# Layout of the second layer's queries: tile, batch, row in place of row, batch, with new instruction orders

## The chip, the cores and the metric

One Trainium2 chip, eight cores, one program on each. The batch of 64 sequences is cut into eight, so each core works on its own 8 sequences and there is no traffic between cores. The time is the device time of the slowest core, in microseconds (us). TensorE multiplies matrices, VectorE (DVE), ScalarE (ACT) and GpSimd (POOL) work on elements, and SyncE (SP) issues all DMAs.

## The reference, cut to what matters

Two layers follow each other on the same sequences: 128 query rows, 77 context rows, width 128, 16 heads of 64.

```python
# layer 0: cross attention with rotary positions, then a gated MLP
q, k, v = rope(h @ Wq), rope(kv @ Wk), kv @ Wv            # 4 key heads, shared by 16
x = x + softmax(q k^T / 8 + mask) v @ Wo
x = x + (silu(n(x) @ Wgate) * (n(x) @ Wup)) @ Wdown
# layer 1: attention with relative positions, then an MLP
q, k, v, r = x Wq, ctx Wk, ctx Wv, pos Wr
ac = (q + content_bias) k^T
bd = rel_shift((q + position_bias) r^T)                   # row i takes columns shifted by i
ef = where(segment, (q + segment_bias) e1, (q + segment_bias) e0)
x1 = layernorm(softmax((ac + bd + ef) / 8) v @ Wo + x)
out = layernorm(relu(x1 @ W1 + b1) @ W2 + b2 + x1)
```

## The kernel before, in words

A core holds 8 sequences ("batches" below, b or f = 0 to 7). They run through layer 0 one behind the other in a software pipeline. Layer 1 follows, and its first steps lie beside the last ones of layer 0. The score block of a batch is 128 rows x (16 heads x 77) and goes through PSUM and the tile `P` in two halves of 8 heads.

The change touches the path of the layer 1 queries:

- `project_q1(b, k, bank)` on TensorE (L433) makes 4 blocks of 128 x 128 of batch b: the transposed queries, two heads to a block, 128 query rows along the free dimension.
- `evict_q1(b, k, bank)` on VectorE (L1643) adds the content bias and writes these 128 x 512 values to `QT1`. There are two such tiles: `QT1a` for batches 0 to 3 and `QT1b` for batches 4 to 7. Within one the order is [8 blocks, 128 rows, 4 batches], so that one batch is every fourth element.
- `gather_queries(f, k)` on ScalarE (L1121) copies one batch's 128 x 512 values out of `QT1` to the contiguous `QC`, which `scores1` (L465) uses.
- `positions(n, banks)` on TensorE (L444) multiplies a "tile" of 32 rows of all 4 batches, which stand side by side (128 columns), with the relative keys `RB` of the 108 shifts that these rows need. There are 2 groups of batches x 4 tiles x 2 halves of heads, n = 0 to 15.
- `evict_positions` on ScalarE (L1107) and VectorE (L1650) copy the products to `ev`, which has two buffers, used in turn by tiles. `store_positions(group, tile)` on SP (L233) writes a buffer to the DRAM scratch `bd_scratch` with one DMA for each batch, 4 per tile. A buffer is written again only when the stores of the tile two before have landed. `load_positions` (L241) reads a batch back with a row pitch that makes the shift, once all four tiles of its group are stored. POOL adds a mask (L2126), and `add_positions` on VectorE (L1656) adds the result to `T`.

There is no scheduler at run time. Each engine's instruction order is written out by hand as a list of calls, in one block for each engine, with semaphores for what has to be waited for and some further waits that only hold an engine's queue back. An engine executes its list strictly in order, so a call whose input is late holds up everything behind it. Such a list is what the change lays anew for TensorE, VectorE, ScalarE and GpSimd. SP's list stays.

At the start, SP issues the loads of all weights one behind the other. `scaled_down` (L1602) and `scaled_gate_and_up` (L1606) multiply the MLP weights of layer 0 in place once the group "mlp0" has landed.

## Time and profile before

| | |
|---|---|
| median of 3 runs | 304.11 us (303.08 to 305.09) |
| the profiled execution's own time | 304.46 us |
| its span on the slowest core, core 4 | 302.7 us |
| spans of the other cores | 299.9 to 300.9 us |
| busy on core 4: TensorE, VectorE, ScalarE, GpSimd | 270.4, 225.5, 215.8, 116.9 us |

The device time is 1.8 us above the span of the slowest core. "Busy" counts matmuls with their pipelined ends, so TensorE's 89% is an upper figure. The chain of work that ended last is followed back from the last instruction to what released it; a step in it lengthens the run unless something else is almost as late.

### The profile page before, as it was taken

The numbers are of one execution on the slowest core, as the hardware profiler recorded it, in microseconds if no ns is written. First come the engines' busy times: TensorE is split into PE (matmuls) and PEld (weight loads), VectorE is DVE, ScalarE is ACT, GpSimd is POOL, SyncE is SP. The second block draws the span as 40 slices with busy tenths as digits, with TensorE's granted clock in tenths as the row PEclk, the third lists the DMA queues.
The fourth block names the chain that finished last, engine by engine and source line by source line (L and its number), as shares of the span: only waits on it lengthen the run. The fifth ranks groups of instructions, "written<-read, shape, count | busy, mean of one in ns | idle before, by whom it ended". The sixth has DMA issues, their size and how long they took to land.

```text
span 302.7 us, 6499 instructions; the slowest of 8 cores (299.9 to 302.7 us)
## 1 busy us (share of the span) xinstructions
PE 270.4 (89%) x2432; PEld 225.6 (75%) x2432; DVE 225.5 (74%) x431; ACT 215.8 (71%) x582; POOL 116.9 (39%) x115
## 2 busy tenths in 40 slices
PE   0599998989999999999989999999989989899882
PEld 0377685676968677786888898878968978788772
DVE  2667966779688977789675799697657887897834
ACT  3357779778966677595566358988798997798931
POOL 0443314636343514752304371261352544354021
PEclk9955999999999999999999999999999999999999
DMA  6999010110004600000566120335360312000000
GB/s 140 284 303 265 14 29 2 45 30 1 2 10 152 194 7 14 10 3 9 208 251 225 44 95 0 117 144 212 119 230 2 126 39 85 4 20 0 2 8 27
DMA packets 14934, 26.24 MB, mean 87 GB/s; under 512 B 5507, under 2 KB 10680, under 8 KB 14776
## 3 DMA queue, kind: packets, MB, share of 16 engines
q1 hardware_dynamic: 14904, 25.84, 25.7%
q8 instruction: 19, 0.31, 0.4%
q14 instruction: 11, 0.09, 0.1%
HBM read 16.54 MB, written 9.29 MB: 85 GB/s over the span
## 4 chain that ended last, share of the span: by engine, by line
PE 55%; ACT 20%; DVE 14%; issue 6%; POOL 2%; DMA 1%; SPq 1%; POOLq 0%; DVEq 0%; ACTq 0%
ACT P L1056 9%; PE ps L380 6%; PE ps L395 5%; PE ps L465 4%; PE ps L373 4%; PE ps L433 4%; PE ps L387 4%; PE ps L480 4%; PE ps L444 3%; PE ps L364 3%; ACT QC L1121 3%; ACT QE L1063 3%; PE ps L85 2%; DVE RS L1517 2%; PE ps L423 2%
## 5 line engine op out<-in xcount | busy, mean ns | idle before, releaser
L1056 ACT ACTIVATE P<-P,MX 128x77 f32<-128x77 f32 x256 | 68.3, 354 | 3.4 <-DVE MX L1512 3.1
L1016 ACT COPY PT<-ps 77x512 f32<-77x512 f32 x64 | 35.8, 589 | 15.7 <-PE ps L380 15.6
L380 PE MATMUL ps<-ident,P 128*77 128x128 f32 x256 | 36.8, 277 | 5.8 <-DVE P L1524 5.8
L1517 DVE TENSOR_REDUCE RS<-P 128x8 f32<-128x616 f32 x32 | 25.4, 792 | 16.9 <-ACT P L1056 16.6
L380 PEld LDWEIGHTS ps<-ident,P 128*77 128x77 f32 x256 | 29.1, 148 | 11.8 <-DVE P L1524 8.6
L395 PE MATMUL ps<-wo,AT 128*128 128x128 f32 x256 | 34.2, 278 | 0.0
L395 PEld LDWEIGHTS ps<-wo,AT 128*128 128x128 f32 x256 | 31.6, 192 | 1.8 <-issue 0.3
L2066 POOL TENSOR_TENSOR T<-QE,rope_q 128x1024 f32<-128x1024 f32 x7 | 17.3, 2477 | 34.4 <-ACT QE L1063 34.4
L2120 POOL TENSOR_TENSOR T<-segf,DS 128x1232 f32<-128x1232 f32 x8 | 19.9, 2487 | 26.6 <-DVE DS L1669 25.2
L1524 DVE TENSOR_TENSOR P<-P,RS 128x616 f32<-128x616 f32 x32 | 26.2, 818 | 0.8
L1512 DVE TENSOR_REDUCE MX<-P 128x8 f32<-128x616 f32 x32 | 25.4, 794 | 0.9
L2130 POOL TENSOR_TENSOR rs<-ve,halfneg 128x1 f32<-128x1 f32 x16 | 9.0, 562 | 38.0 <-DVE ve L1694 35.6
L1020 ACT COPY AT<-ps 128x512 f32<-128x512 f32 x32 | 18.7, 588 | 5.7 <-PE ps L480 3.9
L2126 POOL TENSOR_TENSOR BD<-BD,WM 128x1232 f32<-128x1232 f32 x8 | 20.8, 2598 | 2.0 <-DMA BD<-bd_scratch 2.0
L1506 DVE TENSOR_TENSOR P<-ps,MK 128x616 f32<-128x616 f32 x16 | 12.8, 799 | 10.3 <-PE ps L373 9.9
L373 PE MATMUL ps<-KT,QT 64*128 64x77 f32 x256 | 19.3, 296 | 0.2 <-ACT QT L1033 0.2
L373 PEld LDWEIGHTS ps<-KT,QT 64*128 64x128 f32 x256 | 17.1, 204 | 3.0 <-issue 1.9
L465 PE MATMUL ps<-KT,QC 64*128 64x77 f32 x256 | 17.8, 279 | 1.3 <-ACT PT L1016 1.0
L465 PEld LDWEIGHTS ps<-KT,QC 64*128 64x128 f32 x256 | 15.5, 187 | 3.6 <-ACT PT L1016 1.5
L1662 DVE TENSOR_TENSOR P<-ps,T 128x616 f32<-128x616 f32 x16 | 12.8, 798 | 7.2 <-PE ps L465 7.1
L2077 POOL TENSOR_TENSOR KA<-KS,rope_k 77x256 f32<-77x256 f32 x8 | 8.3, 1038 | 25.1 <-ACT VA L1069 25.1
L387 PE MATMUL ps<-PT,VA 77*64 77x512 f32 x64 | 17.1, 615 | 0.1
(153 smaller groups left out, 634.8 us busy)
## 6 DMA issues: line engine op xcount, KB each, us to landing
bd_scratch<-ev SPq DMA_DIRECT2D x32, 216.0 KB, 2.3
BD<-bd_scratch SPq DMA_DIRECT2D x8, 848.5 KB, 4.9
w_scratch<-BD SPq DMA_DIRECT2D x1, 1648.0 KB, 5.9
wo<-in_wo_dram SPq DMA_DIRECT2D x2, 512.0 KB, 7.3
WM<-w_scratch SPq DMA_DIRECT2D x1, 616.0 KB, 5.5
P<-in_wq_dram SPq DMA_DIRECT2D x2, 256.0 KB, 3.9
XT<-in_xT_dram SPq DMA_DIRECT2D x8, 64.0 KB
XC<-in_x_dram SPq DMA_DIRECT2D x8, 64.0 KB
```

Source lines behind the costliest of these rows:

```text
L373: mm = nc.tensor.matmul(ps[:, S_BANKS[2 * k + u], i * C:(i + 1) * C], QT0[half(u), 4 * k + i, :], KT0[half(u), k, :], start=True, stop=True)
L380: mm = nc.tensor.transpose(ps[0:C, S_BANKS[n], (slot % 4) * S:(slot % 4 + 1) * S], P[:, slot, :], ident[:, :])
L387: mm = nc.tensor.matmul(ps[half(u), k, :], VA0[m % 2][:, 2 * k + u, :], PT[:, 8 * k + 4 * u:8 * k + 4 * u + 4, :], start=True, stop=True)
L395: mm = nc.tensor.matmul(ps[:, 5 if s is a else 4, 0:H], AT[:, c, :], (wo0 if s is a else t["wo1"])[:, c, :], start=(c == 0), stop=(c == CC ...
L465: mm = nc.tensor.matmul(ps[:, S_BANKS[2 * k + u], i * C:(i + 1) * C], QC[f % 2][half(u), 4 * k + i, :], KT1[half(u), 4 * k + i, f % KB, :] ...
L1016: nc.scalar.copy(PT[:, 4 * n:4 * n + 4, :], ps[0:C, S_BANKS[n], :].rearrange("c (n q) -> c n q", n=4)).then_inc(s["pt_out"], 1)
L1056: last = nc.scalar.activation(P[:, n, :], P[:, n, :], ACT.Exp, bias=MX[:, n:n + 1])
L1512: nc.vector.tensor_reduce(MX[:, 8 * k:8 * k + 8], P[:, 8 * k:8 * k + 8, :], AX.X, ALU.max, negate=True).then_inc(s["s_max"], 1)
L1517: nc.vector.tensor_reduce(RS[:, h], P[:, h, :], AX.X, ALU.add).then_inc(s["sum_ready"], 1)
L1524: nc.vector.tensor_tensor(P[:, h, :], P[:, h, :], bcast_last(RS[:, h], C), ALU.mult).then_inc(s["p_normed"], 1)
L2120: nc.gpsimd.tensor_tensor(T[:, :, :], bcast_mid(seg[:, :], NH), bcast_last(DS[:, :], C), ALU.mult).then_inc(e["t_seg"], 1)
L2126: nc.gpsimd.tensor_tensor(BD[f % 2][:, :, 0:C], BD[f % 2][:, :, 0:C], WM[:, :, :], ALU.add).then_inc(e["bd_masked"], 1)
```

## The change

The layout of `QT1` becomes [8 blocks, 4 tiles, 4 batches, 32 rows]. A tile of 32 rows of 4 batches is still 128 neighbouring elements, now batch by batch. A batch is 4 runs of 32 neighbours in each block. `evict_q1` and `gather_queries` follow with 4-dimensional access patterns. The 128 output rows of `positions` come batch by batch too, so the DMA of batch k reads partitions 32k to 32k + 31 of `ev` where it read every fourth one. Numbers and sizes of all instructions and DMAs stay.

```diff
-        QT1 = [sb("QT1a", [128, CC, S, GB]), QT1b[:, :].rearrange("p (c q b) -> p c q b", c=CC, b=GB)]
+        QT1 = [x[:, :].rearrange("p (c t b s) -> p c t b s", c=CC, t=TILES, b=GB) for x in (sb("QT1a", [128, CC * GB * S]), QT1b)]
...
-                                 ev[tile % 2][k:128:GB, :, :].rearrange("s n c -> s (n c)")).then_inc(stored[tile % 2], 16)
+                                 ev[tile % 2][GS * k:GS * (k + 1), :, :].rearrange("s n c -> s (n c)")).then_inc(stored[tile % 2], 16)
...
-                                              QT1[group][half(u), 4 * k + i, GS * tile:GS * (tile + 1), :].rearrange("p s b -> p (s b)"),
+                                              QT1[group][half(u), 4 * k + i, tile, :, :].rearrange("p b s -> p (b s)"),
...
-                nc.scalar.copy(QC[f % 2][:, 4 * k:4 * k + 4, :], QT1[f // GB][:, 4 * k:4 * k + 4, :, f % GB]).then_inc(e["qc_out"], 1)
+                nc.scalar.copy(QC[f % 2][:, 4 * k:4 * k + 4, :].rearrange("p c (t s) -> p c t s", t=TILES), QT1[f // GB][:, 4 * k:4 * k + 4, :, f % GB, :]).then_inc(e["qc_out"], 1)
...
-                nc.vector.tensor_tensor(QT1[b // GB][:, 4 * k:4 * k + 4, :, b % GB], ps[:, bank, :].rearrange("p (n q) -> p n q", n=4),
-                                        bcast_last(cbs[:, 4 * k:4 * k + 4], S), ALU.add).then_inc(e["q_out"], 1)
+                nc.vector.tensor_tensor(QT1[b // GB][:, 4 * k:4 * k + 4, :, b % GB, :], ps[:, bank, :].rearrange("p (n t s) -> p n t s", n=4, t=TILES),
+                                        cbs[:, 4 * k:4 * k + 4].unsqueeze(2).unsqueeze(3).to_broadcast([128, 4, TILES, GS]), ALU.add).then_inc(e["q_out"], 1)
...
+            gather_queries(7, 0)
             evict_attn(4, 0, e)
```

The last line stands for the orders: several hundred calls in four engines' lists keep their number and take another place. Two places are shown. In both files an "order" row is one group of equal instructions; line numbers after the first few hundred differ by 5.

VectorE at the start, before: from the last half of the query weights (`wq_low`) over the rotary step of batch 0 (`T`, `QB`) to the first mask of the scores (`P<-ps,MK`).

```order
L1577 SCALAR_TENSOR_TENSOR wq_low<-P,lns,wq_high 128x512
L1594 TENSOR_SCALAR rope_q<-rope_q 128x128
L1537 TENSOR_TENSOR T<-QE,rope_q 128x1024
L1577 SCALAR_TENSOR_TENSOR wkv_low<-AT,lns,wkv_high 128x512
L1531 TENSOR_TENSOR QB<-QE,rope_q 128x16x32
L1532 TENSOR_TENSOR QB<-QE,rope_q 128x16x32
L1543 TENSOR_TENSOR T<-T,QB 128x1024
L1569 TENSOR_TENSOR sq<-XC 128x256
```

The same place of the changed kernel:

```order
L1582 SCALAR_TENSOR_TENSOR wq_low<-P,lns,wq_high 128x512
L1599 TENSOR_SCALAR rope_q<-rope_q 128x128
L1582 SCALAR_TENSOR_TENSOR wkv_low<-AT,lns,wkv_high 128x512
L1536 TENSOR_TENSOR QB<-QE,rope_q 128x16x32
L1537 TENSOR_TENSOR QB<-QE,rope_q 128x16x32
L1542 TENSOR_TENSOR T<-QE,rope_q 128x1024
L1548 TENSOR_TENSOR T<-T,QB 128x1024
L1607 TENSOR_SCALAR wd<-wd 128x512
L1639 TENSOR_SCALAR RB<-ps,small 128x204 x2
L1611 TENSOR_SCALAR wgu<-wgu,lns 128x1024
```

The key and value weights (`wkv_low`) moved ahead of the rotary step, and the scaling of the MLP weights (`wd`, `wgu`), which stood behind the first softmax and in the third batch, moved to right behind it.

ScalarE in layer 1 around batches 3 to 5, before, where `gather_queries` is `QC<-QT1`, `evict_keys` is `KT<-ps`, `exps` is `P<-P,MX`, `evict_probs` is `PT<-ps` and `evict_attn` is `AT<-ps`:

```order
L1121 COPY QC<-QT1a 128x512
L1121 COPY QC<-QT1b 128x512
L1020 COPY AT<-ps 128x512
L1075 COPY KT<-ps 128x2x154 x2
L1056 ACTIVATE P<-P,MX 128x77 x4
L1020 COPY AT<-ps 128x512
L1137 COPY QB<-ps 77x512
L1121 COPY QC<-QT1b 128x512 x2
L1125 COPY HNT<-ps 128x128
L1137 COPY QB<-ps 77x512
L1075 COPY KT<-ps 128x2x154
```

The same place of the changed kernel:

```order
L1126 COPY QC<-QT1a 128x512
L1080 COPY KT<-ps 128x2x154
L1126 COPY QC<-QT1b 128x512
L1021 COPY PT<-ps 77x512 x2
L1080 COPY KT<-ps 128x2x154
L1061 ACTIVATE P<-P,MX 128x77 x4
L1025 COPY AT<-ps 128x512 x2
L1126 COPY QC<-QT1b 128x512
L1061 ACTIVATE P<-P,MX 128x77 x4
L1142 COPY QB<-ps 77x512
L1130 COPY HNT<-ps 128x128
L1080 COPY KT<-ps 128x2x154
```

The gathers, which stood in pairs, are single now, and three of them have a key eviction or probabilities between.

## Rows read from the trace of the kernel before

**Rows 1.** The page: busy time of the engines, and the chain that ended last.

```profile
PE 270.4 (89%) x2432; PEld 225.6 (75%) x2432; DVE 225.5 (74%) x431; ACT 215.8 (71%) x582; POOL 116.9 (39%) x115
...
ACT P L1056 9%; PE ps L380 6%; PE ps L395 5%; PE ps L465 4%; PE ps L373 4%; PE ps L433 4%; PE ps L387 4%; PE ps L480 4%; PE ps L444 3%; PE ps L364 3%; ACT QC L1121 3%; ACT QE L1063 3%; PE ps L85 2%; DVE RS L1517 2%; PE ps L423 2%
```

**Rows 2.** The cores: span, mean granted TensorE clock as a share of 2.4 GHz.

```profile
core 4: 302.7 us, clock 0.976
...
core 6: 299.9 us, clock 0.995
```

**Rows 3.** Core 4, first 30 us: PE busy (instructions), granted clock, DMA share, GB/s.

```profile
0.00:30.00 30.00, 18.07 (x78) 0.77 0.88 248
```

**Rows 4.** Groups by form: busy us, mean ns | idle before, releaser.

```profile
L1121 ACT COPY QC<-QT1a 128x512 f32<-128x512 f32 x8 | 9.1, 1134 | 0.0
L1643 DVE TENSOR_TENSOR QT1a<-ps,cbs 128x512 f32<-128x512 f32 x8 | 8.6, 1093 | 4.6 <-PE ps L433 4.6
...
L1020 ACT COPY AT<-ps 128x512 f32<-128x512 f32 x32 | 18.7, 588 | 5.7 <-PE ps L480 3.9 <-PE ps L387 1.8
L1552 DVE TENSOR_TENSOR HT<-TH,ps 128x512 f32<-128x512 f32 x8 | 5.5, 684 | 1.1 <-PE ps L414 1.0
L1531 DVE TENSOR_TENSOR QB<-QE,rope_q 128x512 f32<-128x512 f32 x8 | 5.7, 711 | 0.0
L1543 DVE TENSOR_TENSOR T<-T,QB 128x1024 f32<-128x1024 f32 x8 | 10.2, 1269 | 0.2
L1606 DVE TENSOR_SCALAR wgu<-wgu,lns 128x1024 f32<-128x1024 f32 x1 | 0.9, 943 | 0.0
```

**Rows 5.** The chain in order of time, core 4: start, us, what.

```profile
89.84 2.14 DVE QT1a L1643 x2
219.29 2.05 ACT QC L1121 x2
224.41 2.06 ACT QC L1121 x2
244.66 1.04 ACT QC L1121
258.97 0.99 ACT PT L1016 x2
```

**Rows 6.** TensorE in order of time, core 4: start, us, what, idle before and releaser.

```profile
227.48 1.16 PE L493 MATMUL ps<-HNT,w 128*128 128x128 f32 x8 [0.92 <-ACT KT L1075]
...
246.06 0.79 PE L317 MATMUL ps<-ctxT,wk 128*128 128x154 f32 x4 [0.43 <-ACT KT L1075]
```

**Rows 7.** Stores: issue, landing, a stretch (PEclk, DMA share, GB/s), evictions of tiles 2, 3.

```profile
145.39 12.66 SPq L233 DMA_DIRECT2D bd_scratch<-ev  x16
...
DMA to landing us min/median/max: 2.2/2.3/4.2
...
157.00:159.00 2.00, 1.00 0.88 356
...
150.10 0.50 ACT L1107 COPY ev<-ps 128x432 f32<-128x432 f32 x1
...
152.65 0.52 ACT L1107 COPY ev<-ps 128x432 f32<-128x432 f32 x1 [0.16 <-PE ps L444]
```

**Rows 8.** The start: issue of `wd`, its landing, then VectorE of core 6.

```profile
10.92 0.43 SPq L265 DMA_DIRECT2D wd<-in_wd_dram  x1
...
wd<-in_wd_dram SPq DMA_DIRECT2D x1, 256.0 KB, 7.4
...
15.95 0.41 DVE L1569 TENSOR_TENSOR sq<-XC 128x256 f32<-128x256 f32 x1
20.60 0.80 DVE L1506 TENSOR_TENSOR P<-ps,MK 128x616 f32<-128x616 f32 x1 [0.99 <-PE ps L373]
...
27.68 1.76 DVE L1573 TENSOR_SCALAR ms<-ss 128x2 f32<-128x2 f32 x1
30.58 0.79 DVE L1524 TENSOR_TENSOR P<-P,RS 128x616 f32<-128x616 f32 x1
```

More of the change, by code:

```diff
@@ L715, in _ @@
             positions(3, (3, 2))
+            pe.wait_ge(a["at_out"], 14)
+            scores0(7, 0)
             pe.wait_ge(e["bd_out_act"], 3)
@@ L823, in _ @@
             positions(13, (4, 3))
+            transpose_normed1(0)
             weigh_values1(1, 1)
+            pe.wait_ge(e["zt_out"], 1)
+            rows_out(2)
             pe.wait_ge(e["bd_out_act"], 14)
@@ L920, in _ @@
             scores1(5, 1)
-            pe.wait_ge(g["key_out"], 16)
+            pe.wait_ge(e["x1r_out"], 6)
+            transpose_normed1(3)
+            pe.wait_ge(g["key_out"], 15)
+            values(5, 0)
+            project_out(4, 0, e)
             up1(3)
+            pe.wait_ge(e["v_out"], 11)
+            values(5, 1)
+            segments_out(6)
+            project_out(4, 1, e)
             transpose_probs(5, 0, e)
-            segments_out(6)
-            values(5, 1)
-            project_out(4, 1, e)
+            transpose_probs(5, 1, e)
             pe.wait_ge(e["ds_ready"], 7)
             down1(3)
-            transpose_probs(5, 1, e)
             pe.wait_ge(e["pt_out"], 22)
@@ L1190, in _ @@
             evict_position_biases(1, 3)
+            evict_probs(1, 2, a)
             evict_kv(2)
[L1192 removed]
+            evict_probs(1, 3, a)
             evict_keys(1, 0, 4)
             split_high(3)
[L1195 to L1202 removed]
+            evict_qt(2, 0)
+            split_high(4)
+            evict_attn(1, 0, a)
+            evict_attn(1, 1, a)
+            evict_k(2)
+            normed(0)
+            evict_keys(1, 1, 5)
+            evict_keys(1, 2, 4)
+            context_high(1)
             evict_qt(2, 1)
[L1204 to L1205 removed]
             evict_keys(1, 3, 5)
@@ L1315, in _ @@
             evict_qt(7, 1)
+            weight_high_v()
+            normed(5)
+            evict_positions(4, 4)
             exps(7, 0, a)
-            evict_positions(4, 4)
             evict_positions(5, 3)
@@ L1745, in _ @@
             weigh(1, 0, a)
+            mean_squares(4)
+            scaled_queries()
             sums(1, 1, a)
@@ L1939, in _ @@
             attn_residual(2)
-            normed(1, 0)
-            add_positions(4)
-            add_scores(4, 0)
-            statistics(0, 2)
-            mlp_residual(1)
-            variance(0, 2)
-            row_max(4, 0, e)
+            add_positions(4)
+            statistics(0, 2)
+            centre(1, 0)
+            variance(0, 2)
+            add_scores(4, 0)
+            mlp_residual(1)
+            row_max(4, 0, e)
+            statistics(1, 1)
+            normed(1, 0)
+            centre(0, 2)
             evict_rows(4)
-            statistics(1, 1)
-            centre(0, 2)
+            normed(0, 2)
             variance(1, 1)
-            normed(0, 2)
             centre(1, 1)
@@ L1961, in _ @@
             weigh(4, 1, e)
+            variance(0, 3)
+            mlp_residual(2)
             add_positions(5)
-            variance(0, 3)
+            statistics(1, 2)
             centre(0, 3)
-            mlp_residual(2)
+            normed(0, 3)
+            normed(1, 1)
             add_scores(5, 0)
             row_max(5, 0, e)
-            normed(0, 3)
-            normed(1, 1)
-            statistics(1, 2)
+            evict_rows(5)
             variance(1, 2)
-            evict_rows(5)
+            add_scores(5, 1)
+            row_max(5, 1, e)
             sums(5, 0, e)
             weigh(5, 0, e)
-            add_scores(5, 1)
-            row_max(5, 1, e)
             evict_segments(6)
             centre(1, 2)
+            sums(5, 1, e)
+            weigh(5, 1, e)
             attn_residual(4)
             statistics(0, 4)
-            sums(5, 1, e)
-            weigh(5, 1, e)
             mlp_residual(3)
+            add_positions(6)
             variance(0, 4)
+            normed(1, 2)
+            evict_rows(6)
+            add_scores(6, 0)
+            centre(0, 4)
             statistics(1, 3)
-            dve.wait_ge(e["rstd2"], 3)
+            normed(0, 4)
+            row_max(6, 0, e)
             variance(1, 3)
-            add_positions(6)
-            centre(0, 4)
-            evict_rows(6)
-            normed(1, 2)
-            add_scores(6, 0)
-            normed(0, 4)
-            dve.wait_ge(e["out_ready"], 3)
-            centre(1, 3)
-            row_max(6, 0, e)
             add_scores(6, 1)
@@ L2009, in _ @@
             variance(1, 4)
+            attn_residual(5)
+            statistics(0, 5)
             add_positions(7)
@@ L2192, in _ @@
             rstd1(0, 1)
+            masked_positions(4)
+            segments(4)
+            rstd1(0, 2)
+            residual_bias(1)
             rstd1(1, 0)
-            masked_positions(4)
-            pool.wait_ge(e["s_added"], 8)
-            segments(4)
-            residual_bias(1)
-            rstd1(0, 2)
+            residual_bias(2)
+            masked_positions(5)
+            segments(5)
             rstd1(1, 1)
-            masked_positions(5)
-            residual_bias(2)
-            segments(5)
             rstd1(0, 3)
```

628 lines of the change are left out of this document (299 added, 329 removed).

## The prediction

> **What bounds the kernel now.** I read the page first. TensorE is busy 89% of the span, VectorE 74%, ScalarE 71% [rows 1]. That looks like a TensorE bound, but the chain that ended last says otherwise: only 55% of it is TensorE, 20% ScalarE and 14% VectorE (the shares by line are in [rows 1]). So three engines hand work to each other all the way, and time taken off an engine that is not the busiest counts where the chain runs over it. Second, the cores: the slowest, core 4, needs 2.8 us more than core 6 and has the lower mean clock [rows 2]. The whole difference is in the start: in its first 30 us core 4 was granted 0.77 of the clock [rows 3], and later it had all of it. The device time of 304.46 us therefore has some 2 to 3 us in it that depend on how TensorE's clock fared on the unluckiest core. Third, the groups by form, for the two operations that the change rewrites, and for their nearest kin [rows 4]. Fourth, the chain in order of time, for where these two stand in it [rows 5], and TensorE's own waits behind them [rows 6].
>
> **The gather on ScalarE.** 16 copies of 128 x 512 with every fourth element as source take 1134 ns from QT1a, and 3% more from QT1b; the same engine's 128 x 512 copy with a contiguous source takes 588 [rows 4]. The source step of 4 elements is what differs most, and the new form reads runs of 32. The changed copy isn't in the trace, so it has bounds: 1.15 us if runs of 32 are treated as the single elements were, 0.59 if as contiguous ones. VectorE shows that runs of 32 on source and destination are nearly free: 711 ns for 128 x 512 (L1531) against half of 1269 for the contiguous 128 x 1024 (L1543) [rows 4], some 0.08 us. So I take 0.59 to 0.65. What an instruction really occupies is less than its duration, since neighbours overlap: two gathers in a row fill 2.05 us of the chain, 1.03 each, and two contiguous evictions 0.99, 0.50 each [rows 5]. A gather gives back about 0.54 us, 16 of them 8.6 us of ScalarE.
>
> How much of that is on the chain: L1121 is 3% of it [rows 1]. In order of time it is 8 of the 16 gathers, all between 194 and 273 us: two each at 219.29 and 224.41, one at 244.66 [rows 5], and three more single ones like that. 8 x 0.54 = 4.3 us. The other 8 lie beside work of other engines and cost nothing now. Next I ask what is late once they are short. Behind the two pairs TensorE had stood idle 0.92 us until a key eviction that stood behind them was done, and behind the one at 244.66 for 0.43 us [rows 6]; three more waits of this kind are about 0.3 us each. The visible waits sum to some 2.3 us, and matmul records hide a little of each wait with their modelled ends. So between 2.3 and 4.3 us come back; nearer the upper end, as what precedes TensorE's wait in the chain is ScalarE for several us in a row, and the new order puts key evictions between the gathers: **-3.5 us**. Bounds: 0 (TensorE takes over at once) and -8.6.
>
> **The bias add on VectorE.** 16 adds write every fourth element in 1093 ns (QT1a; QT1b the same within 1%). An add from PSUM of the same size with contiguous destination takes 684 [rows 4]. Upper bound unchanged, lower bound the full 0.41 us saved each, 6.6 us in all. On the chain stand 3 of them, two at 89.84 [rows 5] and one some 40 us later, the others lie in the stretch from 160 to 190 us, where TensorE hardly waits. 3 x 0.41 = **-1.2 us**, with 0 and -6.6 as bounds.
>
> **Positions and stores.** The matmuls read 128 neighbouring columns in both forms, so I cost them at nothing. Evictions, bytes and number of DMAs stay. Only the partitions of each store change; I take 0 and treat it under the rivals. Four stores of 216 KB move a tile; the fastest stretch runs at 356 GB/s [rows 7], so a tile of 0.885 MB takes some 2.6 us (2.5 at that rate, and a little for the gaps).
>
> **The new order at the start.** `wd` is issued at 10.92 and takes 7.4 us to land, so at about 18.3 [rows 8]. The changed VectorE list has the scaling of `wd` right behind the rotary step of batch 0, and with it everything up to the first mask. Before, on core 6, this other work filled 15.95 to some 19.6 and the first mask began at 20.60 [rows 8]. Now VectorE stands until 18.3, then does the same 3.7 us plus 0.4 for `wd` plus 0.94 for `wgu` [rows 4]: first mask at about 23.3, 2.7 us later. But the old order lost time again soon after, where the mean of batch 2 (27.68, 1.76 us for 2 elements a row [rows 8]) stood ahead of the last sum; in the new list it stands in the gap between the first two masks, when POOL has nothing beside it. Counting on from 23.3, the last weighting of batch 0 ends near 31.9 against 31.4. I take **+0.5 us**; bounds: 0, and +2.7 if the second half doesn't catch up. It also moves 1.3 us of scaling out of the third batch, and the key weights ahead of the rotary step shorten TensorE's first pause, which I leave at zero.
>
> **The new order elsewhere.** Several hundred moves can't be priced one by one. In the two places shown they go the right way; the tail, from the last attention projection on, keeps its sequence of steps. I take 0, with 2 us either way.
>
> **Sum.** -3.5 - 1.2 + 0.5 = -4.2 us. The profiled execution lies 0.35 us above the median: 304.46 - 4.2 = 300.3 against it, 304.11 - 4.2 = **299.9 us** against the median of the runs. A measurement of this kernel can tell about 1% (3 us) from no change.
>
> **Rivals.**
>
> *TensorE takes over.* For: 89% busy, and in the stretch from 160 to 190 us it never pauses. Against: there are several hundred ns of waits behind the gathers to be had. Then only the smaller of the two sums for waits comes back, 2.3 us, and the reordering gives 0.5 to 1 of it back: 302.5, not to be told from no change. 22%.
>
> *The start stays late.* The first mask's 2.7 us remain, since the softmax of batch 0 gates all behind it: 299.9 + 2.2 = 302.1. 9%.
>
> *The start's low clock goes as well.* TensorE's pause before the key projections gets shorter; if no core is then held at half the clock, 2.8 us between cores 4 and 6 [rows 2] go too: 297.1. 8%.
>
> *The layout doesn't do what it should.* A run of 32 costs as much as 32 single elements, and only the order acts: 304 +/- 2. 3%, as L1531 speaks against it.
>
> *Slower: the stores.* A store now reads 32 neighbouring partitions where it read 32 spread over all 128. If one such DMA runs at half the rate, a tile takes 5.2 us in place of 2.6. The evictions of group 0's tiles follow each other faster than that, and `ev` has two buffers. The first store goes out at 145.39 [rows 7]; that of tile 0 would then land near 152.0 (5.2 us and the 1.5 that a 2.2 us landing has beyond its own bytes), but tile 2 is evicted at 150.10, and tile 3, evicted at 152.65 [rows 7], would wait for tile 1 until about 157. ScalarE and VectorE execute in order, so everything queued behind those evictions, and TensorE through its PSUM banks, is 4.5 us late. Group 1 has 4 to 5 us between tiles, so there some 2 us: 299.9 + 6.5 = 306.4. It decides from about 3.5 us per tile. The trace has all stores spread, so nothing in it excludes this; for the old result speaks that all four stores of a tile are in flight together. 8%, and half of that more than 1% slower.
>
> The Trainium skill, "SBUF — State Buffer", section on the DMA port swizzle, says that bandwidth depends on how many of 16 ports the partitions reach, that 32 neighbours reach 8 of them, good for about 218 GB/s, and that two DMAs in flight don't combine. By that page a tile of 0.885 MB would take an estimated 4.1 us, the waits of tiles 2 and 3 would be about 0.9 and 2.4 us, and the sum would come out near 302.8.
>
> *Slower: the order at large.* One list's new place makes a wait that the others inherit, 3 us or more on top of what is gained, 303 to 309. 6%.
>
> **How the numbers follow.** My forecast of 299.9 (298.2 to 301.8) has 44%, with the rivals 22, 9, 8, 3, 8 and 6. Faster by over 1% is below 301.1: 0.38 of the forecast's 0.44, the 0.08 of the clock, 0.03 of the late start, 0.03 of TensorE's, together 0.52. Slower by over 1% is above 307.2: 0.04 of the stores, 0.04 of the order, 0.01 of the unlucky clock, together 0.09. The rest, 0.39, is within 1%. The range reaches from the clock's case to beyond TensorE's, 296.9 to 304.2, and leaves out the stores, most of the order and the tails.
>
> **What would show it.** After: L1126 (gather) at 0.59 to 0.65 us, L1648 (bias add) at 0.68 to 0.72. In the chain by line the gather falls from 3% to about 1%. ScalarE busy near 207 us, VectorE near 219. TensorE's waits for key evictions between 219 and 250 us mostly gone. Tiles stored at above 300 GB/s as before, and no wait of an `ev` eviction for a store. The first mask near 23 us, but the last weighting of batch 0 near 32. I am wrong if the gather stays above 0.9 us, if TensorE has no less idle time between 190 and 285 us although the gathers are short, or if `ev` evictions wait for DMAs.

## The result, and the profile after

The changed kernel takes 312.5 us (median of 4 executions, 310.2 to 314.5) beside 303.6 of the kernel before in the same session. The ratio is 1.0295, with a 95% interval of 1.0243 to 1.0347: 3% slower. The prediction had said 299.9, with a range of 296.9 to 304.2. (Of one kernel below, the changed one with the old start, only two executions of five were undisturbed, so it has no interval.)

The profiled execution took 314.04 us; its slowest core, core 4, has a span of 312.0. The page of that core has the busy times, TensorE's granted clock in 40 slices, and the chain that ended last by engine and by line:

```profile
PE 277.6 (89%) x2432; PEld 232.5 (75%) x2432; DVE 223.8 (72%) x431; ACT 207.7 (67%) x582; POOL 110.4 (35%) x115
...
PEclk9986998559999999999987999999999999999997
...
PE 60%; DVE 14%; ACT 10%; issue 6%; SPq 4%; DMA 4%; POOL 1%; POOLq 0%; DVEq 0%; ACTq 0%
PE ps L395 6%; PE ps L380 6%; PE ps L465 5%; PE ps L480 5%; PE ps L387 5%; PE ps L373 5%; ACT P L1061 5%; PE ps L317 4%; PE ps L433 3%; PE ps L423 2%; DMA wd<-in_wd_dram 2%; PE ps L85 2%; PE ps L444 2%; DVE RS L1522 2%; DVE P L1529 2%
```

ScalarE does 8.1 us less than in [rows 1], and the gather has left the list of the chain. TensorE is busy 7.2 us longer with the same 2432 instructions. The row of clocks says why: it has an 8 and a 6 in the start, an 8 and two 5 near 50 to 70 us and an 8 and a 7 near 160, where before the start alone was low [rows 3]. In the start this core is no worse off than before (granted clock 0.89 over the first 30 us, 0.77 before); most of the others are. Before, core 4 alone had half clock there for more than 3.4 us. In the changed kernel six cores have it for 6.8 to 17 us, and four have it again for 6.8 to 17 us from 52 to 53 us on. The groups by form (busy, mean ns, idle before) show that the layout did what was asked of it:

```profile
L1648 DVE TENSOR_TENSOR QT1a<-ps,cbs 128x512 f32<-128x512 f32 x8 | 5.5, 686 | 2.6 <-PE ps L433 2.5
...
L1126 ACT COPY QC<-QT1a 128x512 f32<-128x512 f32 x8 | 5.0, 628 | 0.0
```

The bias add fell from 1093 to 686 ns and the gather from 1134 to 628 [rows 4]. Their gain is there, and something larger stands against it. Core 4 in stretches (start:end, us; PE busy, PEld, DVE, ACT, POOL, granted clock, DMA share, GB/s):

```profile
22.00:32.00 10.00, 9.43 (x55) 8.72 (x56) 7.56 (x15) 7.89 (x25) 6.44 (x8) 0.67 0.82 225
...
50.00:62.00 12.00, 11.11 (x48) 7.35 (x50) 4.37 (x9) 6.08 (x16) 4.10 (x7) 0.60 0.10 23
...
150.00:165.00 15.00, 13.05 (x175) 11.79 (x173) 9.97 (x18) 10.87 (x30) 3.11 (x2) 0.89 0.69 174
165.00:185.00 20.00, 18.98 (x143) 16.88 (x141) 12.72 (x20) 6.50 (x16) 7.89 (x4) 0.91 0.45 141
```

The levels are 1.2 and 2.4 GHz, so a mean of 0.67 over 10 us is 6.6 us at the lower one, and 0.60 over 12 us is 9.6. In 50:62 TensorE is busy 11.1 of 12 us and gets through 48 instructions (96 on core 1 of the kernel before). Each low stretch begins while TensorE stands still or up to 2 us after it did (1.97, 2.07 and 1.19 us). Core 4 in order of time, the first of these pauses:

```profile
18.45 0.43 DVE L1607 TENSOR_SCALAR wd<-wd 128x512 f32<-128x512 f32 x1 [2.83 <-DMA wd<-in_wd_dram]
...
20.55 0.75 ACT L1090 ACTIVATE RB<-ps,small 128x204 f32<-128x204 f32 x2 [1.99 <-DVE dse L1626]
...
21.82 0.60 ACT L1038 COPY QT<-ps 128x512 f32<-128x512 f32 x1
...
22.57 1.78 PE L373 MATMUL ps<-KT,QT 64*128 64x77 f32 x14 [1.97 <-ACT QT L1038]
```

VectorE stands 2.83 us for `wd`, which lands where [rows 8] said it would. ScalarE waits 1.99 us for the small terms behind that, and its last eviction of batch 0's queries is behind ScalarE's wait; TensorE waits 1.97 us for it. The second pause, at the last weighting of batch 1:

```profile
46.25 2.22 DVE L1578 TENSOR_SCALAR ms<-ss 128x2 f32<-128x2 f32 x1
...
48.38 0.68 DVE L1603 TENSOR_SCALAR wq<-wq 128x1024 f32<-128x1024 f32 x1
48.98 0.78 DVE L1522 TENSOR_REDUCE RS<-P 128x8 f32<-128x616 f32 x1
...
50.03 0.80 DVE L1529 TENSOR_TENSOR P<-P,RS 128x616 f32<-128x616 f32 x1
...
50.89 1.10 PE L380 MATMUL ps<-ident,P 128*77 128x128 f32 x8 [2.07 <-DVE P L1529]
```

Ahead of that weighting VectorE does the mean of batch 4's squares, which takes 2.22 us for 2 elements a row (0.17 us at 21.85 on the same core), and the scaling of layer 1's query weights (`wq`).

The third place is the position stage. The page's stores land later than in [rows 7], 3.6 us in place of 2.3, and on core 7 the evictions wait for them:

```profile
bd_scratch<-ev SPq DMA_DIRECT2D x32, 216.0 KB, 3.6
```

```profile
153.45 0.61 DVE L1655 COPY ev<-ps 128x432 f32<-128x432 f32 x1 [1.22 <-DMA bd_scratch<-ev]
...
153.71 0.52 ACT L1112 COPY ev<-ps 128x432 f32<-128x432 f32 x1 [1.79 <-DMA bd_scratch<-ev]
```

Read so far, this looks like the rival of the stores plus a bad start. The experiments say otherwise about the stores.

### The profile page after: what moved, and what is told of

The parts are those of the page before. It is cut to its first block, busy times and chain, and to the rows that moved or that the text cites. A ratio compares the mean times of both kernels' runs of the same rounds, so it can differ in the third digit from the quotient of the medians.

```text
span 312.0 us, 6498 instructions; the slowest of 8 cores (304.2 to 312.0 us)
## 1 busy us (share of the span) xinstructions
PE 277.6 (89%) x2432; PEld 232.5 (75%) x2432; DVE 223.8 (72%) x431; ACT 207.7 (67%) x582; POOL 110.4 (35%) x115
## 4 chain that ended last, share of the span: by engine, by line
PE 60%; DVE 14%; ACT 10%; issue 6%; SPq 4%; DMA 4%; POOL 1%; POOLq 0%; DVEq 0%; ACTq 0%
PE ps L395 6%; PE ps L380 6%; PE ps L465 5%; PE ps L480 5%; PE ps L387 5%; PE ps L373 5%; ACT P L1061 5%; PE ps L317 4%; PE ps L433 3%; PE ps L423 2%; DMA wd<-in_wd_dram 2%; PE ps L85 2%; PE ps L444 2%; DVE RS L1522 2%; DVE P L1529 2%
## 5 line engine op out<-in xcount | busy, mean ns | idle before, releaser
L1021 ACT COPY PT<-ps 77x512 f32<-77x512 f32 x64 | 35.1, 584 | 18.0 <-PE ps L380 17.8
L380 PE MATMUL ps<-ident,P 128*77 128x128 f32 x256 | 34.7, 277 | 5.8 <-DVE P L1529 5.7
L395 PE MATMUL ps<-wo,AT 128*128 128x128 f32 x256 | 33.3, 277 | 0.0
L1529 DVE TENSOR_TENSOR P<-P,RS 128x616 f32<-128x616 f32 x32 | 28.8, 901 | 0.8
L373 PE MATMUL ps<-KT,QT 64*128 64x77 f32 x256 | 20.4, 305 | 2.7 <-ACT QT L1038 2.0
L373 PEld LDWEIGHTS ps<-KT,QT 64*128 64x128 f32 x256 | 18.0, 213 | 5.7 <-issue 3.9
L387 PE MATMUL ps<-PT,VA 77*64 77x512 f32 x64 | 18.3, 659 | 0.9 <-ACT PT L1021 0.9
L433 PEld LDWEIGHTS ps<-x1T,wq 128*128 128x128 f32 x128 | 15.4, 191 | 2.8 <-DVE HT L1557 1.0
L2096 POOL TENSOR_TENSOR rs<-ms,halfneg 128x1 f32<-128x1 f32 x8 | 4.4, 552 | 36.7 <-DVE ms L1570 36.7
```

The costliest lines, as they stand in the source:

```text
L373: mm = nc.tensor.matmul(ps[:, S_BANKS[2 * k + u], i * C:(i + 1) * C], QT0[half(u), 4 * k + i, :], KT0[half(u), k, :], start=True, stop=True)
L380: mm = nc.tensor.transpose(ps[0:C, S_BANKS[n], (slot % 4) * S:(slot % 4 + 1) * S], P[:, slot, :], ident[:, :])
L387: mm = nc.tensor.matmul(ps[half(u), k, :], VA0[m % 2][:, 2 * k + u, :], PT[:, 8 * k + 4 * u:8 * k + 4 * u + 4, :], start=True, stop=True)
L395: mm = nc.tensor.matmul(ps[:, 5 if s is a else 4, 0:H], AT[:, c, :], (wo0 if s is a else t["wo1"])[:, c, :], start=(c == 0), stop=(c == CC ...
L433: mm = nc.tensor.matmul(ps[:, bank, i * S:(i + 1) * S], t["wq1"][:, c * 128:(c + 1) * 128], x1T[:, b, :], start=True, stop=True)
L1021: nc.scalar.copy(PT[:, 4 * n:4 * n + 4, :], ps[0:C, S_BANKS[n], :].rearrange("c (n q) -> c n q", n=4)).then_inc(s["pt_out"], 1)
```

## The experiments

The new kernel is the layout (five places in the code) plus four new lists. Since every list holds the same operations, they can be joined at points where all engines have done the same ones: after 54 operations of TensorE, 67 of ScalarE, 42 of VectorE and 15 of GpSimd (the mask of batch 2, some 57 us), near 140 us (ahead of the position stage) and near 177 us (behind it). Ratios are to the kernel before in the same session, with 95% intervals.

### The layout and the order apart

```diff
# layout alone: the five edits to QT1's shape, its readers and writers and the stores; all lists as before
-ev[tile % 2][k:128:GB, :, :].rearrange("s n c -> s (n c)")
+ev[tile % 2][GS * k:GS * (k + 1), :, :].rearrange("s n c -> s (n c)")
# order alone: the four new lists, none of these edits
# new start alone: the new lists up to the first point, none of these edits
```

> The new layout with all four engines' orders as they were before. Theory of the order (the new order at the start costs most): the order being the old one, the gain of the gathers and of the bias adds shows, 299.5 to 301 us. Theory of the stores (storing 32 neighbouring partitions costs the time): the stores land in about 3.6 us in place of 2.3, the evictions of the position stage wait for them as in the changed kernel, and the kernel stands at 303 us or above. If the layout were the cause of the whole loss: 312 us.

> The four new orders with the old layout. Theory of the order: 312 us or above (the loss of the changed kernel, without what the gathers give back: up to 316). Theory of the stores: within 1 us of the kernel before, 303 to 305 us, since no store reads neighbours here.

> The kernel before with the new orders up to the mask of batch 2 (about the first 55 us), and the old orders and the old layout otherwise. Theory of the start: the pauses of TensorE ahead of batch 2 and the half clock after them come back, the mask of batch 2 is 2 to 5 us later than before, and the kernel takes 307 to 309 us. Rival, that the loss is made in later stretches of the order (weights of the second layer, the position stage): within 1 us of 303.6.

Measured: layout alone 301.9 us, ratio 0.9936 (0.9913 to 0.9959); order alone 313.9, 1.0331 (1.0279 to 1.0383); new start alone 310.6, 1.0223 (1.0186 to 1.026). The order makes the loss, two thirds of it in the first 57 us, and the layout gains 0.6%. Of the layout alone, the page's row of the stores, then ScalarE on core 4:

```profile
bd_scratch<-ev SPq DMA_DIRECT2D x32, 216.0 KB, 3.6
```

```profile
148.60 0.94 ACT L1107 COPY ev<-ps 128x432 f32<-128x432 f32 x2 [0.58 <-DMA bd_scratch<-ev]
151.90 0.94 ACT L1107 COPY ev<-ps 128x432 f32<-128x432 f32 x2 [1.36 <-DMA bd_scratch<-ev]
```

The stores land as late as in the changed kernel, ScalarE waits 1.2 us for them (mean of the cores, 1.8 to 2.2 on five of them; 0.3 before), and the kernel is faster all the same. The rate is seen on core 1 in two stretches (DMA share and GB/s are the last columns):

```profile
145.00:147.00 2.00, 1.81 (x32) 1.66 (x29) 1.55 (x3) 1.29 (x4) 0.00 (x0) 1.00 1.02 256
147.00:149.00 2.00, 1.72 (x31) 1.54 (x28) 1.06 (x2) 1.26 (x5) 0.00 (x0) 1.00 1.06 277
```

On core 6, the second addition of the scores and the last weighting stand here at

```profile
177.12 0.80 DVE L1662 TENSOR_TENSOR P<-ps,T 128x616 f32<-128x616 f32 x1
...
279.20 0.80 DVE L1524 TENSOR_TENSOR P<-P,RS 128x616 f32<-128x616 f32 x1
```

and before at 176.95 and 281.53. So the stores' waits and the bias adds together change the first 177 us by +0.2 on this core (+0.4 in the median of the cores), and 2.5 us come back behind it, where the gathers are (2.5 in the median too).

The new start alone brings the low clock back. TensorE on core 1 in order of time, then two stretches of the same core:

```profile
23.11 1.99 PE L373 MATMUL ps<-KT,QT 64*128 64x77 f32 x16 [1.95 <-ACT QT L1036]
...
54.72 1.10 PE L380 MATMUL ps<-ident,P 128*77 128x128 f32 x8 [2.07 <-DVE P L1526]
```

```profile
20.00:40.00 20.00, 17.59 (x85) 14.49 (x83) 14.03 (x32) 12.91 (x40) 7.93 (x12) 0.66 0.55 164
50.00:65.00 15.00, 12.32 (x101) 9.09 (x100) 10.19 (x16) 11.56 (x34) 6.78 (x9) 1.00 0.11 31
```

In 20:40 TensorE is busy 17.59 us with 85 instructions; before, the same core was busy 17.59 us there too, with 147. Busy time at half the clock is not work done. The second pause leaves this core at full clock, while six others fall to half near 51 to 53 us.

### The stores, spread again

```diff
-bd[GB * group + k, first:first + GS * (PITCH + 1)].rearrange("(s e) -> s e", s=GS)[:, 0:NH * CW],
-ev[tile % 2][GS * k:GS * (k + 1), :, :].rearrange("s n c -> s (n c)")
+bd[GB * group:GB * (group + 1), first:first + GS * (PITCH + 1)].rearrange("b (s e) -> b s e", s=GS)[:, k:GS:GB, 0:NH * CW],
+ev[tile % 2][k:128:GB, :, :].rearrange("s n c -> s (n c)")
```

> As the kernel with the layout alone, but each of a tile's four stores reads every fourth partition (eight rows of each of four batches), as before, in place of 32 neighbours. Theory of the stores: they land in about 2.3 us again, no eviction of the position stage waits for one, and the kernel is 1 to 4 us faster than with the layout alone. Theory of the order: the two kernels are within 1 us of each other, whatever the stores take to land.

Measured: 339.2 us, ratio 1.1154 (1.1108 to 1.12). Neither theory had this. Core 1, 145 to 170 us, and the issue of the stores:

```profile
145.00:170.00 25.00, 12.98 (x140) 11.98 (x137) 8.63 (x16) 7.96 (x25) 1.48 (x1) 0.78 0.24 91
```

```profile
145.51 24.42 SPq L233 DMA_DIRECT2D bd_scratch<-ev  x16
```

The DMA engines are busy 0.24 of the time at 91 GB/s, where the layout alone had 0.70 and 203: a quarter of them works. The DRAM side of such a store has three dimensions, and the outermost is 4 batches. The Trainium skill, "DMA: Bandwidth & Descriptors", section "Why a DMA increments its semaphore by 16 and not by 1", says that the number of DMA engines is the largest up to 16 that divides the slowest dimension of both sides, so 4 here; the trace agrees. The run doesn't tell what spread stores are worth, since it changed two things: the partitions of a store, and the number of engines that carry it. It does show that stores at a quarter of the engines cost 35 us here; the forecast's rival had half the rate and 6.5 us. Spread stores on all engines with the new layout were not run. What the neighbouring ones cost with the old lists is bounded by the layout alone, at the 0.4 us above.

### The position stage, with either layout

```diff
# new lists only between 140 and 177 us; on VectorE (TensorE, ScalarE and GpSimd change likewise)
-evict_positions(2, 5)
-evict_positions(3, 2)
 row_max(7, 0, a)
+evict_positions(4, 5)
 mask(7, 1)
-evict_positions(4, 5)
+evict_positions(5, 2)
 row_max(7, 1, a)
-evict_positions(5, 2)
```

> The new layout, the new orders only from about 140 to 177 us (the position stage and what stands beside it), the orders of before ahead of it and behind it. Theory: here the new order puts the evictions of the position tiles so that they wait for the stores; TensorE pauses, half clock follows at 150 to 165 us on several cores, and the kernel takes 304 to 306 us. Rival (the later loss is made between 57 and 140 us): 302 us as with the layout alone.

> The same new orders of the position stage, with the old layout, whose stores read every fourth partition and landed in 2.3 us. Theory of the stores: no eviction waits for a store, no half clock at 150 to 165 us, and the kernel stands within 1 us of the one before, 303 to 304.5 us. Rival (the order itself makes the pause, whatever the stores take): 1 to 3 us slower than before, and half clock as with the new layout.

Measured: with the new layout 306.6 us, ratio 1.0064 (1.0036 to 1.0091), against 0.9936 for the layout alone, so +1.3%; with the old layout 309.6, 1.019 (1.0141 to 1.0238), so +1.9%. The rival holds: the order itself makes the pause, whatever the stores take to land. VectorE waits for stores 2.3 us with the new layout and 2.0 with the old one (mean of the cores, same lists), and 0 to 0.04 with the old lists. The stores land in 3.6 us with the new layout and in 2.8 with the old one. Half clock begins at 150 to 152 us on six cores with the new layout, and at 151 to 153 us on five with the old one. Core 4 with the new layout, in order of time:

```profile
149.51 0.61 DVE L1651 COPY ev<-ps 128x432 f32<-128x432 f32 x1 [2.34 <-DMA bd_scratch<-ev]
149.78 0.52 ACT L1108 COPY ev<-ps 128x432 f32<-128x432 f32 x1 [2.92 <-DMA bd_scratch<-ev]
...
150.39 3.61 PE L444 MATMUL ps<-RB,QT1a 64*128 64x108 f32 x32 [2.29 <-DVE ev L1651]
```

and core 4 with the old layout:

```profile
149.63 0.61 DVE L1651 COPY ev<-ps 128x432 f32<-128x432 f32 x1 [1.94 <-DMA bd_scratch<-ev]
149.90 0.52 ACT L1108 COPY ev<-ps 128x432 f32<-128x432 f32 x1 [2.52 <-DMA bd_scratch<-ev]
```

The new order puts tile 1's evictions ahead of the first mask and tile 2's ahead of the second. On core 4 VectorE is ready for tile 2's at 147.17, 4.1 us after the first store's issue, where with the old lists it was 5.4; the buffer is free 5.3 to 6.5 us after it (8 cores).

### A third tile, and the products of batch 6

```diff
# a third tile for the evictions; its own semaphore for each tile
+ev.append(part(sb("ev_third", [128, NH * CW]), 0, [NH, CW]))
+ev = [ev[t % TILES % 3] for t in range(2 * TILES)]
# and, in the second of the two kernels, VectorE's products back in their old place
+gate_times(6)
+up_times(6)
 evict_rows(0)
 evict_q1(5, 0, 0)
 add_positions(0)
-gate_times(6)
-up_times(6)
```

> The new layout with the new orders of the position stage, as in the run that took 306.6 us, and a third tile for the evictions, so that the third position tile's evictions wait for no store and the fourth's for the first tile's. Theory (the new order asks for the evicted tile before its last contents are stored; TensorE then waits for the eviction, 1.2 to 2.3 us, and half clock follows): waits for stores fall from 2.3 us on each engine to below 0.5, no half clock at 150 to 165 us, and the kernel takes 302 to 303.5 us. Rival (the rest of the new order costs, the masks that stand behind the evictions): 305 to 307 us.

> The kernel of 308.3 us (new layout, new orders of the position stage, a third tile for the evictions) with one more edit: VectorE's two products of batch 6 (0.67 and 0.69 us) stand ahead of the first addition of the positions, where they stood before, and no more behind it. Theory: the addition waits for GpSimd's masked positions, and runs 3.7 us beside them; with the products ahead of it TensorE's wait of 1.0 to 3.1 us at 170 to 174 us and the half clock on five cores go, and the kernel takes 301.5 to 303 us. Rival (the products were late anyway): 305 us or above.

Measured: third tile alone 308.3 us, ratio 1.0187 (1.0118 to 1.0255); with the products moved back as well 303.3, 0.9971 (0.9934 to 1.0009). With the third tile no engine waits for a store any more, and no core has half clock at 150 us, but the kernel is not faster than with two tiles (306.6), it is 1.2% slower: the theory that these waits were the loss fell. The low clock comes later instead: over 168 to 182 us five cores are granted 0.62 to 0.82 of the clock, and on three of them half clock begins near 173 us. Why this kernel is slower than the one with two tiles isn't shown. What stands behind the waits is core 1 of the first kernel:

```profile
165.96 5.13 POOL L2131 TENSOR_TENSOR BD<-BD,WM 128x1232 f32<-128x1232 f32 x2 [2.43 <-DMA BD<-bd_scratch]
168.64 3.74 DVE L1661 TENSOR_TENSOR T<-T,BD 128x1232 f32<-128x1232 f32 x1 [2.31 <-POOL BD L2131]
...
173.01 0.69 DVE L1557 TENSOR_TENSOR HT<-TH,ps 128x512 f32<-128x512 f32 x1
...
173.75 2.07 PE L427 MATMUL ps<-HT,wd 128*128 128x128 f32 x8 [3.14 <-DVE HT L1557]
```

and of the second:

```profile
162.32 5.14 POOL L2131 TENSOR_TENSOR BD<-BD,WM 128x1232 f32<-128x1232 f32 x2
...
166.71 0.69 DVE L1557 TENSOR_TENSOR HT<-TH,ps 128x512 f32<-128x512 f32 x1
...
168.11 1.43 DVE L1661 TENSOR_TENSOR T<-T,BD 128x1232 f32<-128x1232 f32 x1
```

VectorE reaches the addition of the positions 2.31 us before GpSimd's masked positions are ready, and then needs 3.74 us for it beside GpSimd's next one, against 1.43 where GpSimd is done. The two products, which need nothing of this, are stuck behind it, and TensorE with them. Moving these two calls gives back 5 us, with the third tile in place; without it they were not moved back, so what the waits for stores cost by themselves stays open. No core has half clock there any more, but over 168 to 182 us two cores are still granted 0.81 of the clock and two 0.96. The changed kernel has the same picture at 176 to 181 us on core 1 (an addition of 3.69 us, and TensorE waiting 1.02). On all eight cores of the changed kernel the first addition takes 3.68 to 3.74 us, and 1.43 or 1.44 before.

### The start, by engine

```diff
# old kernel, one edit on VectorE
 weigh(1, 0, a)
+mean_squares(4)
+scaled_queries()
 sums(1, 1, a)
 weigh(1, 1, a)
...
# new start: VectorE's list of before / VectorE's and GpSimd's of before / all new, but these two calls behind weigh(1, 1, a)
```

> The kernel before (old layout, old orders) with one edit on VectorE: the mean squares of batch 4 and the scaling of the queries' bias rows stand ahead of the last sums and weighting of batch 1 in place of behind them. Theory of the pause (two small operations ahead of a weighting that TensorE waits for let it stand still for about 2 us, and half clock follows for 7 to 10 us): half clock begins near 50 us on most cores, and the kernel takes 306 to 309 us. Rival (the wait itself costs, about 1.5 us, and the clock stays): 304.5 to 306 us.

> The new start in the orders of TensorE, ScalarE and GpSimd, but VectorE's start as before; old layout and old orders after it. The pause at 50 us should be gone, that at 23 us (TensorE waits for ScalarE's last eviction of batch 0's queries) should stay, since both its engines keep the new order. If each pause carries about half of the 6.5 us: 306 to 308 us. If the later pause carries all: 303.5 to 304.5 us. If the earlier one carries all: 310 us.

> The new orders of TensorE and ScalarE alone in the start, those of VectorE and GpSimd as before. The kernel with only VectorE's order put back took 308.1 us. If GpSimd's new order (which puts the bias columns and the batch statistics elsewhere) makes the rest of the loss: 303.5 to 305 us. If TensorE's and ScalarE's order makes it: 307 to 309 us.

> The new start (310.6 us in its own run), with VectorE's two small operations (mean squares of batch 4, scaling of the queries' bias rows) put back behind the last weighting of batch 1. Theory: TensorE's pause of 2.07 us at 50 us falls to 1 us or less, the half clock at 51 to 53 us goes on most cores, and the kernel takes 307 to 309 us. Rival (the start is late anyway, and the pause moves to the next wait): 310 us or above.

Measured: the two operations moved in the old kernel 305.2 us, ratio 1.0043 (1.0017 to 1.007); new start with VectorE's old list 308.1, 1.0142 (1.0098 to 1.0186); with GpSimd's old list too 307.7, 1.0146 (1.011 to 1.0181); new start with the two operations put back 312.3, 1.0249 (1.0179 to 1.032). So the two operations that I had picked out are not the loss: alone they bring a wait and no low clock near 50 us, and without them the new start is no better. There TensorE's pause at the weighting falls to 0.33 us, but one of 1.72 us follows at the next rotary step, and five cores have half clock from 53 to 58 us on: the pause moved, as the rival had it. TensorE's and ScalarE's new lists make 1.5 of the 2.2%, GpSimd's nothing that can be told, VectorE's the rest. How TensorE's and ScalarE's lists do it is seen on core 7 of that kernel:

```profile
28.35 2.89 POOL L2068 TENSOR_TENSOR T<-QE,rope_q 128x1024 f32<-128x1024 f32 x1 [0.42 <-ACT QE L1066]
...
28.94 2.58 DVE L1571 TENSOR_TENSOR sq<-XC 128x256 f32<-128x256 f32 x1
...
32.07 0.36 PE L358 MATMUL ps<-ident,KA 77*128 77x77 f32 x2 [0.83 <-ACT DW L1027]
...
33.32 0.79 DVE L1526 TENSOR_TENSOR P<-P,RS 128x616 f32<-128x616 f32 x1
...
34.17 1.10 PE L380 MATMUL ps<-ident,P 128*77 128x128 f32 x8 [1.74 <-DVE P L1526]
```

```profile
34.00:44.00 10.00, 9.83 (x52) 6.41 (x52) 5.04 (x11) 4.76 (x11) 1.11 (x2) 0.66 0.08 21
```

The squares of batch 2 take 2.58 us beside GpSimd's rotary product (0.41 at the start of the kernel [rows 8]), so the weighting of batch 0 is late. In the old kernel GpSimd's product stretched the mean of this batch (1.76 us, [rows 8]), and TensorE had one pause of 1.44 us. In the new order TensorE also pauses 0.83 us for `DW` just before, and then 1.74; seven of eight cores get half the clock from 32 to 35 us on, six of them for 6.8 us or more, where in the kernel before none had it there.

### A pause, empty and filled

```diff
+for i in range(5):    # ahead of weigh(1, 1, a) in both
+    nc.vector.tensor_reduce(SPARE[:, 8 * i:8 * i + 8], bcast_mid(rope_q[:, 0:D], 8), AX.X, ALU.add)
...
-for u in range(2):    # in the second only: batch 1, first half
+for u in [0, 1] * (3 if (m, k) == (1, 0) else 1):
```

> The kernel before with one edit: five reductions of a constant table (about 0.7 us each, into a spare tile) ahead of VectorE's last weighting of batch 1, which comes about 3.3 us later for it. TensorE has work for about 1 us of this, so it stands for about 2.2 us near 48.6 us. Theory of the clock (a pause of some 2 us brings half clock, where 1.4 us did not): half clock for 7 to 10 us begins near 52 us on most cores, and the kernel takes 307 to 310 us. Rival (only the wait counts): no half clock, 305.5 to 307 us.

> The same five reductions, and TensorE does the weighting of the first half of batch 1's values three times over in place of once (about 2.2 us more of work just ahead of the pause). The transposes wait as long, but TensorE stands for less than 1 us. Theory of the clock: the clock stays, and the kernel takes 305.5 to 307 us, 2 to 4 us less than with the pause left empty. Rival (only the wait counts): both kernels within 1 us.

Measured: 312.9 us, ratio 1.0278 (1.0237 to 1.0319), and 310.5, 1.02 (1.017 to 1.023). Core 7, empty and then filled, TensorE in order of time and 50 to 66 us:

```profile
52.35 1.14 PE L381 MATMUL ps<-ident,P 128*77 128x128 f32 x4 [2.04 <-DVE P L1528]
...
50.00:66.00 16.00, 13.49 (x67) 10.33 (x67) 9.41 (x17) 7.22 (x19) 6.18 (x8) 0.57 0.08 17
```

```profile
52.05 0.66 PE L381 MATMUL ps<-ident,P 128*77 128x128 f32 x4 [0.33 <-DVE P L1528]
...
55.95 0.63 PE L365 MATMUL ps<-ident,T 128*128 128x128 f32 x4 [2.27 <-DVE T L1547]
...
50.00:66.00 16.00, 12.94 (x102) 9.61 (x98) 12.98 (x21) 9.82 (x29) 5.85 (x8) 1.00 0.15 34
```

The late weighting reaches TensorE at the same distance in both: it stands 2.04 us in the one and 0.33 in the other. After the empty pause all eight cores have half clock that begins between 51 and 57 us, six of them for 6.8 us or more; after the filled one two have it. The filled kernel does more work and is 2.4 us faster; that is what filling the pause saves, and the clock is what differs. It is not a clean test of the length of a pause, though: the filled kernel has a pause of 2.27 us 3 us later, on every core, and the clock stays on six of them. So the length alone doesn't decide it, and what does isn't shown. The greater share is the lateness itself: the median span of the filled kernel is 306.2 us against 301.2 of the kernel before run beside it, and of these 5.0 us TensorE's second wait, 2.27 us for the next rotary step, the first one, 0.33, and the added matmuls, 1.7, are 4.3. The rival's figure of 305.5 to 307 was too low for both.

### What is left

```diff
# changed kernel with the old lists in the start
# changed kernel with the old lists in the start and in the position stage
# new layout, old lists up to 177 us, new ones behind; the last of them with a third tile for the evictions
```

> The changed kernel with the orders of before up to the mask of batch 2 (54 operations of TensorE, 67 of ScalarE, 42 of VectorE, 15 of GpSimd), all else as changed. If the start alone makes the loss: the changed kernel's time less the 6.5 us of the new start, and no more than the layout alone, 302 to 303 us. If the later orders cost too (rival): 305 to 307 us, with half clock after the waits of the position stage (150 to 162 us) on some cores.

> The changed kernel with the orders of before in its two suspected places, the start (to the mask of batch 2) and the position stage (140 to 177 us); new layout, and the new orders in the rest. If the two places make the whole loss: 301 to 302.5 us, as with the layout alone. If the new order of the first layer between 57 and 140 us costs too: 304 us or above.

> The new layout, the orders of before up to about 177 us (to the end of the position stage), and the new orders from there (the second layer). If the second layer's new order gains, 299 to 301 us; if it changes nothing, 302 us as with the layout alone; if it costs, 303 us or above.

> The new layout, the old orders up to 177 us, the new ones in the second layer (301.6 us) and a third tile for the evictions. ScalarE's 1.2 us of waits for stores go; what they cost is at most the 0.4 us by which the position stage's end came later than before: 301 to 301.6 us, within the measurement of no change.

Measured: old start 305.1 and 305.8; old start and old position stage 301.6, ratio 0.9946 (0.9919 to 0.9974); new lists only in the second layer 301.6, 0.9927 (0.9893 to 0.9962); the same with a third tile 299.6, 0.9898 (0.9848 to 0.9947). Two places make the whole loss, and the changed kernel without them is as fast as the layout alone (0.9936, with overlapping intervals). The last is the fastest seen, 1.0% faster than before and, by the two ratios, 4% faster than the changed kernel; from the same kernel without the third tile it can't be told.

## Why the prediction was wrong

The step that failed is the order: "**The new order at the start**" at +0.5 us with +2.7 as its bound, and "**The new order elsewhere**" at 0 with 2 either way. The runs give +2.2% (6.5 us) for the start and +1.3% (some 4 us) for the position stage with this layout; with the layout's -0.6% and the second layer's -0.1% they make +2.8%, where 2.95% was measured (a sum that takes the parts to be independent; each was run by itself).

- *The start.* As far as the term reached, it was nearly right: VectorE had `wd` at 18.45 on core 4 (forecast: 18.3), the first mask of batch 0 began at 21.1 to 23.0 (forecast: 23.3), and the last weighting of batch 0 began at 31.5 in the median of the cores, 31.3 before. What failed is that it counted the delay of one chain and stopped there. The first mask of batch 2 begins 5.4 us later than before (61.8 against 56.4, medians), so the loss of the start is made behind the point where the term ended. It didn't ask where TensorE would stand still meanwhile, though the working used exactly that for the kernel before: core 4's 2.8 us from a low clock in its first 30 us. TensorE paused 1.97 us at 20.6 us for an eviction behind the small terms, and six cores ran 7 to 17 us at half clock, where TensorE gets through fewer instructions in the same busy time (85 against 147 above). A rival said that the start's low clock might go; none said that more of it might come, beside 0.01 for "the unlucky clock".
- *The order elsewhere.* It was priced at 0 because it couldn't be priced move by move. One move in the position stage was worth 5 us once the third tile was in place: the products of batch 6 behind the addition of the positions. Another, the evictions of tile 2 ahead of the second mask, makes waits of 2 to 3 us for stores, but no run shows what these cost alone. Both put work that TensorE waits for behind a wait on another queue.
- *The rival of the order at large* had the right sign and mechanism ("a wait that the others inherit") with 6%, and a ceiling of 309. The ceiling was too low, as half clock comes on top of the wait.
- *The stores.* Priced at 0, and that holds in effect: at most 0.4 us at 177 us in the layout alone. The sign to look for (no eviction waits for a store) did not hold, and neither did the rate: full stretches of 2 us run at 256 to 277 GB/s with the layout alone on core 1 (two of them are shown above), and at 353 before. The Trainium skill, "SBUF — State Buffer", sections "Door 1: The DMA port swizzle" and "Can I just issue two DMAs to hit both halves?", has 32 neighbours at about 218 GB/s and transfers in flight that don't combine; the trace shows a loss of that kind, but a smaller one, and the measured rate decides. The loss was cheap because the old lists ask for a tile's buffer just when it comes free. The waits that the changed kernel shows come from its order, as the same lists with the old layout have them too.
- *The gather.* Duration 628 ns (0.59 to 0.65 forecast) and ScalarE busy 207.7 us (207 forecast). TensorE has less idle time behind it, as the forecast's sign wanted: it is busy 91.7 to 92.8 of the 95 us from 190 to 285, and 89.1 to 89.2 before. With the old lists the gathers' worth was -2.5 us, not -3.5: of the two sums in the working, that of the waits (2.3) was the better one.
- *The bias add.* 686 ns as forecast, but nothing of the 1.2 us came back. VectorE's two adds stood in the chain at 89.84, and others took their place: with the layout alone the masks of batches 2 to 6, up to 125 us, begin within 0.2 us of where they did (median of the cores). VectorE is busy 223.8 us where 219 was forecast: the adds gave 6.1 us, but the weightings' mean rose from 818 to 901 ns and the first addition of the positions from 1.43 to 3.68 us.

Not shown by an experiment of its own: that VectorE's long operations are caused by GpSimd's beside them. The trace speaks for it. The addition of the positions takes 1.43 us where GpSimd is done, and up to 3.75 where it isn't. The Trainium skill, "SBUF — State Buffer", section "SBUF: two separate sides", has the rule: VectorE (with two operands in SBUF, or in a two-port mode) and GpSimd share a pair of ports, and whichever comes first holds it for its whole instruction. A batch's mean squares (0.4 us alone), 2.58 beside a product of 2.89, agree with it. Also open are what decides whether a pause is followed by half clock, and which single move of TensorE or ScalarE in the start brings the pause at 32 us.

## What to carry to other kernels

A change of layout and a new order are two changes; measured together, the 0.6% of the one was buried under 3.3% of the other. When an order is laid anew, look at each place where an engine that others feed gets behind a wait on a DMA or a slower engine, and put work that needs nothing of it ahead. Price a new pause of TensorE as the wait plus the low clock that may follow, on the unluckiest of eight cores, and follow it beyond the step where the chain seems to have caught up.

## What the hardware showed that was not expected

- A pause of 2.04 us at 50 us was followed by 6.8 us or more of half clock on six of eight cores. With the same lateness and the pause cut to 0.33 us two cores had it, although a pause of 2.27 us came 3 us later on all eight. The one of 1.44 us in the kernel before was followed by none. It differs between cores in the same execution, and the time is the slowest core's: with the new layout and the position stage's new lists the spans go from 299.6 to 304.7 us.
- Stores whose DRAM side has 4 as outermost dimension ran at 91 GB/s with a DMA share of 0.24, and 16 of them took SyncE 24.4 us to issue, against 13.
- An operation of VectorE on 128 x 256 elements took 2.58 us beside one of GpSimd, and 0.41 alone.
- In both kernels with the position stage's new lists and a third tile, four cores were granted 0.81 of the clock, a value between half and full, for stretches of 3 to 15 us that begin near 168 us. The kernel before had no such stretch.
